# A two-layer transformer block on one core: the order of the first loads, memsets and warm-ups

## The chip, the cores and the metric

The kernel runs on one core of one Trainium2 chip. The metric is the device time of one execution in microseconds. The kernel before was timed three times: 2137.30, 2141.64 and 2145.08 us, so a median of 2141.64 us. One more execution was recorded by the hardware profiler; all rows below come from that one. In the rows PE is the TensorE (matmul), PEld its loading of weights, DVE the VectorE, ACT the ScalarE, POOL the GpSimd engine and SP the SyncE; a q behind an engine's name is its instruction queue, which issues DMAs. L123 is line 123 of the kernel before.

## The reference

Two layers on x of 4 x 512 tokens with 256 features, in float32. Each layer is an attention and a mixture of experts, each behind a layer normalisation and added to x:

```python
x = x + L0_attn(layernorm(x))   # latent attention, 16 heads of 128, no mask
x = x + L0_ffn(layernorm(x))    # 64 experts, the best 8 of a token, and a shared one
x = x + L1_attn(layernorm(x))   # 16 heads of 16, causal, with alibi biases
x = x + L1_ffn(layernorm(x))    # 8 experts of capacity 640, the best 2
```

The change lies in the first of the four. Its core is:

```python
c_kv = lin(h, W_DKV_w, W_DKV_b)                      # 64 features
k = lin(c_kv, W_UK_w, W_UK_b)                        # 16 heads x 128
v = lin(c_kv, W_UV_w, W_UV_b)
c_q = lin(h, W_DQ_w, W_DQ_b)                         # 192 features
q = lin(c_q, W_UQ_w, W_UQ_b)
probs = softmax(einsum('bqhd,bkhd->bhqk', q, k) * scale)
output = lin(einsum('bhqk,bkhd->bqhd', probs, v), W_O_w, W_O_b)
```

## The kernel before

The program is written out by hand for each engine: every engine has its own list of instructions, in order, and semaphores connect the lists. Each of the four parts is one or more blocks, with a barrier of all engines between blocks. The function `latent` is the first block. x lies in on-chip memory throughout, as 16 tiles of 128 tokens; a batch is four tiles.

`latent` works on latents. It multiplies the weights of queries and keys into one matrix for each head ("absorb"), so that a score is a product of the 192 (and a bias) query latents with the 64 key latents. To keep float32 accuracy at the speed of float32r, most operands are split into a high and a low half: ScalarE writes the high half as it copies a product out of the accumulators, and VectorE writes what is left.

For batch 0 the opening runs as follows; for batches 1 to 3 the same jobs are slipped between the heads of the batch before.

- Loads. SyncE issues x of batch 0, w_uq, x of batches 1 to 3 (L326 to L329), then waits for VectorE's memsets (`filled`), then carries the two rows of key biases of each head to where they are used (`load_bias`, L323). Between heads 1 and 2 it clears the buffer of a later stage in device memory by eight stores of zeros (L335). ScalarE issues seven small loads (w_dkv, w_dq and biases, L638), w_uk (L639), w_uv (L640) and w_o (L641). SyncE's queue and ScalarE's queue are the two hardware queues of the profile, q1 and q10.
- Constants. GpSimd sets a row of ones, eps, the identity (L87, L89), zero and one rows of several tiles (L350 to L356), and last the zeros that SyncE stores (L358). VectorE sets rows of `c_first` and `q_low` (L776 to L780) ahead of anything else.
- Normalisation. VectorE takes means and variances (L786, L789), ScalarE the square root (L647), VectorE the reciprocal (L794) and the four normalised tiles (L893).
- Seven `prepare` jobs of batch 0, each into an accumulator bank of its own: TURN0 and TURN1 transpose the normalised tiles (L452) and ScalarE copies them back (L656); LATENT is the product with w_dkv (L468), ROWS the same transposed, in 64-column matmuls (L457, L458), QUERY1 and QUERY2 the product with w_dq (L468); KEYBIAS comes after the absorption. ScalarE copies each (L662, L667, L672, L676), VectorE writes its low half. The TensorE goes from LATENT to QUERY2 without waiting for any of these copies. Before TURN0 it waits for all seven small loads; before the absorption for w_uq and w_uk.
- `absorb`: 64 small matmuls (L476, L477) in four groups, whose results ScalarE, VectorE and GpSimd split.
- Then the 64 heads of the four batches (16 a batch): queries, scores, maximum, exponential, scaling, transposes, mixing. `values` and `bias` (L486, L492) use w_uv and w_o between heads 10 and 14 of batch 0. The means and variances of batches 1 to 3 are taken by VectorE between the first pairs of rows of head 0 and 1 (`statistics` in the loop, L786).

The lists that the change touches begin like this (ScalarE, TensorE, VectorE):

```python
act.wait_ge(consts, 2)            # L740
deviations(0, 1, 0)
act.wait_ge(small_loaded, 16 * 7)
for i in range(KEYBIAS):
    prepare(0, i, banks[2 + i])
...
pe.wait_ge(made, 2)               # L592
pe.wait_ge(consts, 1)
pe.wait_ge(small_loaded, 16 * 7)
...
statistics(0, QT)                 # L889, behind the memsets of L776 to L780
```

Of the kernel before, what the change touches and what calls it, by code (L numbers as in the profile page):

```python
# [18 lines left out]
F32 = mybir.dt.float32  # L19
F32R = mybir.dt.float32r  # L20
U32 = mybir.dt.uint32
ACT = mybir.ActivationFunctionType
AX = mybir.AxisListType

P = 128
# [155 lines left out]
def latent(nc, x, ident, eps, psum, banks, dispatched, ins):  # L181
# [5 lines left out]
    with ExitStack() as ctx:  # L187
# [6 lines left out]
        HG0 = 4  # L194
        PIECES = 7
        scale_q = float(1.0 / np.sqrt(np.float32(HD0)))

# [6 lines left out]
        stats, meanvar = sb("stats", [P, NT, 6]), sb("meanvar", [P, NT, 2])  # L204
        std, rstd = sb("std", [P, NT]), sb("rstd", [P, NT])
        xn, xnT = sb("xn", [P, QT, D]), sb("xnT", [P, DC, S])
# [103 lines left out]
        with nc.Block() as block:  # L310
            @block.sync
            def _(sp):
# [13 lines left out]
                load_x(0)  # L326
                sp.dma_start(w_uq[:, :, :], ins["w_uq"].rearrange("(h p) k -> p h k", p=P)).then_inc(uqk_loaded, 16)
                for b in range(1, B):
                    load_x(b)  # L329
# [14 lines left out]
            @block.gpsimd  # L344
            def _(pool):
                pool.memset(ones_row[:, :], 1.0).then_inc(consts, 1)
                pool.memset(eps[:, :], EPS).then_inc(consts, 1)
# [8 lines left out]
                pool.memset(cq2_ones[SPLIT - 1:SPLIT, :, :].bitcast(F32), 1.0).then_inc(rows_set, 1)  # L356
                pool.wait_ge(rows_set, 2)
                pool.memset(zeros, 0.0).then_inc(zero_set, 1)  # L358

# [45 lines left out]
                copy_query(0)  # L405
                pool.wait_ge(zero_set, 1)
                for g in range(H0 // HG0):
# [26 lines left out]
            def _(pe):  # L434
# [138 lines left out]
                def mixes(k):  # L573
# [16 lines left out]
                    m.then_inc(mixed, 1)  # L590

                pe.wait_ge(made, 2)  # L592
                pe.wait_ge(consts, 1)
                pe.wait_ge(small_loaded, 16 * 7)
# [34 lines left out]
            def _(act):  # L629
# [9 lines left out]
                act.dma_start(w_uk[:, :, :], ins["w_uk"].rearrange("(h p) k -> p h k", p=P)).then_inc(uqk_loaded, 16)  # L639
                act.dma_start(w_uv[:, :, :], ins["w_uv"].rearrange("(h p) k -> p h k", p=P)).then_inc(uvo_loaded, 16)  # L640
                act.dma_start(w_o[:, :, :], ins["w_o"].rearrange("(h p) k -> p h k", p=P)).then_inc(uvo_loaded, 16)  # L641

                def deviations(b, batches, n):

                    act.wait_ge(meanvar_done, QT * (b + batches))
                    at = slice(QT * b, QT * (b + batches))
                    act.activation(std[:, at], meanvar[:, at, 1], ACT.Sqrt, bias=eps[:, 0:1]).then_inc(std_done, 1)  # L647
# [91 lines left out]

                act.wait_ge(consts, 2)  # L740
                deviations(0, 1, 0)
                act.wait_ge(small_loaded, 16 * 7)
                for i in range(KEYBIAS):
                    prepare(0, i, banks[2 + i])
# [30 lines left out]
            def _(dve):  # L775
                dve.memset(c_first[KV:SPLIT, :, :].bitcast(F32), 0.0).then_inc(c_zeroed, 1)  # L776
                dve.wait_ge(c_zeroed, 1)
                dve.memset(c_first[KV:KA, :, :].bitcast(F32), 1.0)
                dve.memset(c_first[SPLIT - 1:SPLIT, :, :].bitcast(F32), 1.0)
                dve.memset(q_low[KV:SPLIT, :, :].bitcast(F32), 0.0).then_inc(filled, 1)  # L780

# [110 lines left out]
                for t in range(QT):  # L892
                    dve.tensor_scalar(xn[:, t, :], x[:, t, :], meanvar[:, t, 0:1], rstd[:, t:t + 1],  # L893
                                      ALU.subtract, ALU.mult).then_inc(normed, 1)
                dve.wait_ge(small_loaded, 16 * 7)
                for i in range(KEYBIAS):
# [1378 lines left out]
```

## Time and profile before

| | us |
|---|---|
| median of three runs | 2141.64 |
| profiled execution, device time | 2136.82 |
| its span, first to last instruction | 2135.2 |
| mean granted TensorE clock | 0.907 |
| busy: PE / DVE / ACT / POOL | 1769.1 / 1116.2 / 890.8 / 717.7 |

The profile's time axis starts at the first instruction. The device time has 1.6 us more than the span. Busy time is the union of an engine's instructions; issuing a DMA and waiting are not counted. The granted clock is given as a share of full speed: 1.00 is 2.4 GHz and 0.50 is 1.2 GHz.

### The profile page before, as it was taken

The numbers are of one execution on the slowest core, as the hardware profiler recorded it, in microseconds if no ns is written. First come the engines' busy times: TensorE is split into PE (matmuls) and PEld (weight loads), VectorE is DVE, ScalarE is ACT, GpSimd is POOL, SyncE is SP. The second block draws the span as 40 slices with busy tenths as digits, with TensorE's granted clock in tenths as the row PEclk, the third lists the DMA queues.
The fourth block names the chain that finished last, engine by engine and source line by source line (L and its number), as shares of the span: only waits on it lengthen the run. The fifth ranks groups of instructions, "written<-read, shape, count | busy, mean of one in ns | idle before, by whom it ended". The sixth has DMA issues, their size and how long they took to land. (4 is left out here: it accounts for less than half of the span.)

```text
span 2135.2 us, 35578 instructions
## 1 busy us (share of the span) xinstructions
PE 1769.1 (83%) x11482; PEld 1462.2 (68%) x11482; DVE 1116.2 (52%) x2691; ACT 890.8 (42%) x1885; POOL 717.7 (34%) x667
## 2 busy tenths in 40 slices
PE   4899999999994599999999995588888740999990
PEld 2678788788874488888888884355555530899980
DVE  2776677777774334443444444376676540535432
ACT  2666676667661223332333221266576420222210
POOL 2444545445543234443444332000000115133326
PEclk8899999999995699999999998698998955999995
DMA  4200000000000222222222210000000013323304
GB/s 133 100 1 2 1 2 2 1 2 1 2 1 1 87 90 89 85 68 93 89 88 73 80 63 11 20 2 2 1 1 1 2 40 110 108 86 106 110 19 130
DMA packets 84126, 101.61 MB, mean 48 GB/s; under 512 B 16734, under 2 KB 60127, under 8 KB 83935
## 3 DMA queue, kind: packets, MB, share of 16 engines
q1 hardware_dynamic: 72477, 83.10, 12.2%
q0 software_dynamic: 4480, 13.64, 2.0%
q10 hardware_dynamic: 7044, 3.43, 0.6%
q8 instruction: 51, 0.84, 0.2%
q14 instruction: 74, 0.61, 0.1%
HBM read 82.55 MB, written 17.32 MB: 47 GB/s over the span
## 5 line engine op out<-in xcount | busy, mean ns | idle before, releaser
L401 POOL TENSOR_TENSOR l_probs<-l_probs,l_inverses 128x512 f32<-128x512 f32 x256 | 260.9, 1042 | 294.1 <-DVE l_inverses L875 294.1
L1323 POOL TENSOR_TENSOR scaled<-gate,weight 128x512 f32<-128x512 f32 x132 | 170.7, 1293 | 330.0 <-ACT gate L1277 330.0
L1356 DVE TENSOR_TENSOR hidden<-psum,scaled 128x512 f32<-128x512 f32 x132 | 91.3, 692 | 345.9 <-POOL scaled L1323 345.9
L1277 ACT ACTIVATE gate<-psum 128x512 f32<-128x512 f32 x132 | 79.0, 599 | 381.8 <-PE psum L1223 381.8
L862 DVE TENSOR_REDUCE l_neg_max<-psum 128x2 f32<-128x1024 f32 x128 | 156.5, 1222 | 81.3 <-PE psum L561 80.9
L1223 PE MATMUL psum<-xT_hi,w_hi 128*128 128x512 f32 x528 | 166.0, 396 | 13.6 <-POOL w_lo L1330 13.5
L721 ACT ACTIVATE l_probs<-psum,l_neg_max 128x512 f32<-128x512 f32 x256 | 175.2, 698 | 1.4 <-DVE l_neg_max L862 1.3
L730 ACT CAST l_probsT_hi<-psum 128x512 fp32r<-128x512 f32 x256 | 139.4, 596 | 74.1 <-PE psum L569 73.9
L868 DVE TENSOR_TENSOR l_probsT_lo<-psum,l_probsT_hi 128x512 fp32r<-128x512 f32 x256 | 163.6, 674 | 12.1 <-ACT l_probsT_hi L730 12.0
L1236 PE MATMUL psum<-w_hi,hidden_hi 128*128 128x256 f32 x528 | 151.7, 287 | 17.2 <-DVE hidden_lo L1361 14.0
L1223 PE MATMUL psum<-xT_lo,w_hi 128*128 128x512 f32 x528 | 164.0, 391 | 0.0
L1223 PE MATMUL psum<-xT_hi,w_lo 128*128 128x512 f32 x528 | 163.5, 391 | 0.0
L569 PE MATMUL psum<-ident,l_probs 128*128 128x128 f32 x1024 | 141.7, 279 | 13.1 <-POOL l_probs L401 12.7
L1236 PE MATMUL psum<-w_hi,hidden_lo 128*128 128x256 f32 x528 | 150.5, 285 | 0.0
L1236 PE MATMUL psum<-w_lo,hidden_hi 128*128 128x256 f32 x528 | 150.4, 285 | 0.0
L569 PEld LDWEIGHTS psum<-ident,l_probs 128*128 128x128 f32 x1024 | 121.8, 143 | 39.1 <-POOL l_probs L401 23.4
L1663 ACT ACTIVATE probs<-neg_scores,neg_max 128x512 f32<-128x512 f32 (+3 forms) x258 | 131.0, 556 | 38.4 <-DVE neg_max L1720 24.1
L583 PE MATMUL psum<-l_probsT_hi,l_c_parts 128*128 128x256 f32 x512 | 146.3, 306 | 0.2 <-DVE l_UT L886 0.2
L1595 PE MATMUL psum<-ident,probs 128*128 128x128 f32 x640 | 110.9, 299 | 32.4 <-DVE probsT L1728 26.5
L1595 PEld LDWEIGHTS psum<-ident,probs 128*128 128x128 f32 x640 | 77.4, 149 | 79.8 <-DVE probsT L1728 44.2
L1720 DVE CUSTOM_DVE_ANT_0 neg_scores<-psum,biases 128x512 f32<-128x512 f32 (+3 forms) x260 | 118.7, 489 | 19.4 <-ACT probs L1663 18.3
L1361 DVE TENSOR_TENSOR hidden_lo<-hidden,hidden_hi 128x512 fp32r<-128x512 f32 x132 | 120.2, 910 | 4.0 <-ACT hidden_hi L1283 3.9
(271 smaller groups left out, 4235.4 us busy)
## 6 DMA issues: line engine op xcount, KB each, us to landing
weight<-comb_dram SPq DMA_DIRECT2D x264, 128.0 KB, 2.8
w<-in_w SPq DMA_DIRECT2D x16, 1024.0 KB, 5.4
w_raw<-in_w_gu SPq DMA_DIRECT2D x33, 256.0 KB, 2.9
dispatched_dram<-l_UT SPq DMA_DIRECT2D x8, 640.0 KB, 6.1
rows<-dispatched_dram SPq DMA_DIRECT2D x8, 640.0 KB, 6.4
returned_dram<-outs POOLq DMA_DIRECT2D x8, 640.0 KB, 3.9
w_raw<-in_w_d SPq DMA_DIRECT2D x33, 128.0 KB, 2.9
x<-in_hidden SPq DMA_DIRECT2D x4, 512.0 KB, 10.9
```

The source lines that it names most:

```text
L401: pool.tensor_tensor(probs[:, q, :], probs[:, q, :], inverses[:, k % 4, i:i + 1].to_broadcast([P, S]), ALU.mult).then_inc(scaled, 1)
L569: m = pe.transpose(ps_t[i][:, c * P:(c + 1) * P], probs[:, 2 * (k % 2) + i, c * P:(c + 1) * P], ident[:, :])
L583: m = pe.matmul(to, c_parts[:, par, c, :], probsT_hi[:, i, c, :], start=(c == 0), stop=(c == QT - 1))
L721: m = act.activation(probs[:, q, :], ps_s[q], ACT.Exp, bias=neg_max[:, k % 4, i:i + 1], accum_out=sums[:, k % 4, i:i + 1])
L730: act.copy(probsT_hi[:, k % 2, :, i * P:(i + 1) * P], ps_t[i].rearrange("p (k n) -> p k n", k=QT)).then_inc(hi_done, 1)
L862: dve.tensor_reduce(neg_max[:, k % 4, :], two, AX.X, ALU.max, negate=True).then_inc(maxed, 1)
L868: dve.tensor_tensor(probsT_lo[:, k % 2, :, at], ps_t[i].rearrange("p (k n) -> p k n", k=QT), probsT_hi[:, k % 2, :, at].bitcast(F32), ALU. ...
L1223: m = pe.matmul(to, w[:, p, at:at + P], xs[:, c, b * S:(b + 1) * S], start=(w is w_hi and xs is xT_hi and c == 0), stop=(w is w_lo and c = ...
L1236: m = pe.matmul(ps_o[b % 2][:, q * D:(q + 1) * D], hs[:, u, q * P:(q + 1) * P], w[:, p, GU:GU + D], start=(first and q % 2 == 0 and j == 0 ...
L1323: pool.tensor_tensor(scaled[:, u, :], gate[:, u, :], weight[:, buffer, :], ALU.mult).then_inc(scaled_done, 1)
L1595: m = pe.transpose(ps_t[k % 2][:, j * P:(j + 1) * P], probs[:, k % 8, j * P:(j + 1) * P], ident[:, :])
L1663: act.activation(probs[:, k % 8, 0:keys(k)], neg_scores[:, k % 8, 0:keys(k)], ACT.Exp, bias=neg_max[:, i:i + 1], scale=-1.0).then_inc(expe ...
```

## The change

The parameter `WARM` and a tile `warm` are new. On SyncE, x of batches 1 to 3 is issued after the first `prepare` job of the TensorE. On GpSimd the zeros are set first instead of last, and a wait further down is for the two copies instead. The TensorE multiplies the zeros by the identity four times before it waits for the small loads. ScalarE no longer issues w_uv and w_o with the other loads, takes a square root of eps as soon as that is set, and issues w_uv and w_o behind its copies of TURN0 and TURN1. VectorE sets its constant rows behind the normalised tiles.

```diff
+        WARM = 4
...
             def _(sp):
...
                 sp.dma_start(w_uq[:, :, :], ins["w_uq"].rearrange("(h p) k -> p h k", p=P)).then_inc(uqk_loaded, 16)
+                sp.wait_ge(side_made, 1)
                 for b in range(1, B):
                     load_x(b)
...
             def _(pool):
+                pool.memset(zeros, 0.0).then_inc(zero_set, 1)
                 pool.memset(ones_row[:, :], 1.0).then_inc(consts, 1)
...
-                pool.wait_ge(rows_set, 2)
-                pool.memset(zeros, 0.0).then_inc(zero_set, 1)
...
                 copy_query(0)
-                pool.wait_ge(zero_set, 1)
+                pool.wait_ge(copied, 2)
...
+                pe.wait_ge(zero_set, 1)
                 pe.wait_ge(made, 2)
+                for _ in range(WARM):
+                    pe.matmul(banks[0], ident[:, :], zeros[:, 0:S], start=True, stop=True)
                 pe.wait_ge(consts, 1)
                 pe.wait_ge(small_loaded, 16 * 7)
...
                 act.dma_start(w_uk[:, :, :], ins["w_uk"].rearrange("(h p) k -> p h k", p=P)).then_inc(uqk_loaded, 16)
-                act.dma_start(w_uv[:, :, :], ins["w_uv"].rearrange("(h p) k -> p h k", p=P)).then_inc(uvo_loaded, 16)
-                act.dma_start(w_o[:, :, :], ins["w_o"].rearrange("(h p) k -> p h k", p=P)).then_inc(uvo_loaded, 16)
...
                 act.wait_ge(consts, 2)
+                act.activation(warm[:, :], eps[:, :], ACT.Sqrt)
                 deviations(0, 1, 0)
                 act.wait_ge(small_loaded, 16 * 7)
-                for i in range(KEYBIAS):
+                for i in (TURN0, TURN1):
+                    prepare(0, i, banks[2 + i])
+                act.dma_start(w_uv[:, :, :], ins["w_uv"].rearrange("(h p) k -> p h k", p=P)).then_inc(uvo_loaded, 16)
+                act.dma_start(w_o[:, :, :], ins["w_o"].rearrange("(h p) k -> p h k", p=P)).then_inc(uvo_loaded, 16)
+                for i in range(LATENT, KEYBIAS):
                     prepare(0, i, banks[2 + i])
...
             def _(dve):
-                dve.memset(c_first[KV:SPLIT, :, :].bitcast(F32), 0.0).then_inc(c_zeroed, 1)
-                dve.wait_ge(c_zeroed, 1)
-                dve.memset(c_first[KV:KA, :, :].bitcast(F32), 1.0)
-                dve.memset(c_first[SPLIT - 1:SPLIT, :, :].bitcast(F32), 1.0)
-                dve.memset(q_low[KV:SPLIT, :, :].bitcast(F32), 0.0).then_inc(filled, 1)
...
                                       ALU.subtract, ALU.mult).then_inc(normed, 1)
+                dve.memset(c_first[KV:SPLIT, :, :].bitcast(F32), 0.0).then_inc(c_zeroed, 1)
+                dve.wait_ge(c_zeroed, 1)
+                dve.memset(c_first[KV:KA, :, :].bitcast(F32), 1.0)
+                dve.memset(c_first[SPLIT - 1:SPLIT, :, :].bitcast(F32), 1.0)
+                dve.memset(q_low[KV:SPLIT, :, :].bitcast(F32), 0.0).then_inc(filled, 1)
                 dve.wait_ge(small_loaded, 16 * 7)
```

## Rows read from the trace of the kernel before

**Rows 1.** Busy by window: stretch, length, busy (instructions) per engine, clock, DMA share, GB/s.

```profile
100.00:600.00 500.00, 488.98 (x2920) 408.94 (x2919) 367.47 (x596) 341.78 (x803) 249.68 (x252) 0.98 0.01 2
```

**Rows 2.** Timeline of the opening: start us, us, engine, line, operation, [idle before, releaser].

```profile
1.98 6.64 SPq L316 DMA_DIRECT2D x<-in_hidden  x3
5.07 0.38 ACTq L639 DMA_DIRECT2D l_w_uk<-in_w_uk  x1
5.48 4.17 ACTq L640 DMA_DIRECT2D l_w_uv<-in_w_uv  x1
6.99 0.36 DVE L789 BATCH_NORM_AGGREGATE l_meanvar<-l_stats 128x2 f32<-128x6 f32 x4
9.67 7.86 ACTq L641 DMA_DIRECT2D l_w_o<-in_w_o  x1
17.62 1.28 ACT L647 ACT_TABLE_LOAD   x1 [17.62 <-issue]
18.92 0.30 ACT L647 ACTIVATE l_std<-l_meanvar,eps 128x4 f32<-128x4 f32 x1
...
20.34 1.94 PE L452 MATMUL psum<-ident,l_xn 128*128 128x128 f32 x8 [20.34 <-DVE l_xn L893]
```

**Rows 3.** The same timeline from the second transpose copy to the absorption.

```profile
22.32 0.59 ACT L656 COPY l_xnT<-psum 128x512 f32<-128x512 f32 x1 [0.21 <-PE psum L452]
...
22.96 3.54 PE L468 MATMUL psum<-l_xnT,l_w_dkv 128*64 128x512 f32 x4 [0.68 <-ACT l_xnT L656]
...
30.62 6.69 PE L468 MATMUL psum<-l_xnT,l_w_dq 128*128 128x512 f32 x8
...
37.24 0.43 PE L476 MATMUL psum<-l_w_uk,l_w_uq 128*128 128x65 f32 x2
```

**Rows 4.** ScalarE's DMA queue, 8.75 to 9.00 and 9.00 to 9.25: packets, MB, share.

```profile
q10 hardware_dynamic: 10, 0.00, 4.9%
...
q10 hardware_dynamic: 72, 0.02, 36.5%
```

**Rows 5.** Timeline of GpSimd's memsets: first, end of the identity, last.

```profile
0.94 0.19 POOL L346 MEMSET l_ones_row<- 1x128 f32 x1 [0.29 <-POOLq L2267]
...
1.55 0.29 POOL L89 TENSOR_SCALAR_AFFINE_SELECT ident<-ident 128x128 f32<-128x128 f32 x1 [0.24 <-POOL ident L87]
...
7.81 1.17 POOL L358 MEMSET l_UT<- 128x1280 f32 x1
```

**Rows 6.** Timeline of the TensorE, the same product for batch 1.

```profile
115.41 1.93 PE L468 MATMUL psum<-l_xnT,l_w_dkv 128*64 128x512 f32 x4
```

**Rows 7.** Busy by window in the opening; the seventh number group is the granted clock.

```profile
22.00:24.00 2.00, 1.32 (x4) 0.42 (x3) 0.00 (x0) 0.69 (x2) 0.00 (x0) 1.00 1.10 348
...
28.00:30.00 2.00, 2.00 (x13) 1.69 (x12) 0.08 (x1) 0.00 (x0) 0.00 (x0) 0.91 0.00 0
...
46.00:48.00 2.00, 0.00 (x0) 0.00 (x0) 1.30 (x6) 0.54 (x3) 0.19 (x1) 0.68 0.00 0
```

**Rows 8.** Timeline of ScalarE, copies of LATENT and QUERY2.

```profile
26.54 0.68 ACT L662 ACTIVATE l_c_second<-psum,l_b_dkv_col 64x512 fp32r<-64x512 f32 x1 [3.63 <-PE psum L468]
...
37.35 0.68 ACT L676 ACTIVATE l_cq<-psum,l_b_dq 64x512 fp32r<-64x512 f32 x1 [2.22 <-PE psum L468]
```

**Rows 9.** Instructions of line L316, the four loads of x.

```profile
DMA to landing us min/median/max: 4.5/10.9/12.0
```

**Rows 10.** DMA issues: tile, queue, operation, count, size, us from issue to landing.

```profile
l_w_o<-in_w_o ACTq DMA_DIRECT2D x1, 2048.0 KB, 16.7
...
l_w_uk<-in_w_uk ACTq DMA_DIRECT2D x1, 520.0 KB, 12.9
```

**Rows 11.** Instructions that read w_uv and w_o: ns min/median/max, first and last start.

```profile
L486 PE MATMUL psum<-l_w_o,l_w_uv x32: 379/379/431, 162.5 to 187.4; 128*64 128x256 f32 x32
```

**Rows 12.** Timeline of VectorE: last of four memsets, first statistics of batch 1.

```profile
4.72 0.91 DVE L780 MEMSET l_q_low<- 33x1024 f32 x1 [0.25 <-issue]
...
65.96 1.07 DVE L786 BATCH_NORM_STATS2 l_stats<-x 128x6 f32<-128x256 f32 x3
```

More of the change, by code:

```diff
@@ L204, in latent @@
         stats, meanvar = sb("stats", [P, NT, 6]), sb("meanvar", [P, NT, 2])
-        std, rstd = sb("std", [P, NT]), sb("rstd", [P, NT])
+        std, rstd, warm = sb("std", [P, NT]), sb("rstd", [P, NT]), sb("warm", [P, 1])
         xn, xnT = sb("xn", [P, QT, D]), sb("xnT", [P, DC, S])
```

## The prediction, on record before the run

> **What bounds the kernel now.** I read the stretches of the program first (busy time by window), then the opening in order of time, then the two DMA queues in quarter microseconds, then the clock. In the middle of the attention the TensorE is the bound: 488.98 us busy of 500 between 100 and 600 [rows 1]. Work that fills an engine like this moves as a block: if it starts earlier by some microseconds, everything behind it, separated by barriers, ends earlier by as much. So the question is only when the first work of the attention starts.
>
> In the opening the last wait is not data. x of batch 0 is there and its last mean and variance is done at 6.99 + 0.36 = 7.35 us, but ScalarE takes its square root at 18.92 us [rows 2]. In between it issues two loads, w_uv (4.17 us) and w_o (7.86 us), and only then loads the square-root table (1.28 us) [rows 2]. Reciprocal and normalisation follow, and the TensorE makes its first transpose at 20.34 us [rows 2]. From there to the first matmul that absorbs the weights (37.24 us) it is a chain of TensorE and ScalarE without long gaps [rows 3]. I price the change against the profiled execution: 2136.8 us, a span of 2135.2 and 1.6 around it. It lies 4.8 us under the median shown, 2141.6; the sum is made against the first and carried to the second.
>
> **Step 1: the first transpose.** Three things must be ready for it now, and I take the latest.
> (a) The normalised rows. With w_uv, w_o and the table out of the way, ScalarE can take the root 0.05 us after 7.35. From the root to the transpose took 20.34 - 18.92 = 1.42 us [rows 2], so 8.8 us. The new warm-up of the table costs a load (1.28 us) and an activation (0.30 us) [rows 2], behind the issue of w_uk (5.07 + 0.38 = 5.45 us [rows 2]): they end at 7.0, hidden behind mean and variance by 0.3 us. Without that cover the root would move by what is missing, of which the first 0.5 us cost nothing, by (b).
> (b) The seven small loads, which the TensorE waits for before any transpose. On ScalarE's queue 10 packets without measurable bytes pass between 8.75 and 9.00 us, then 72 packets with 0.02 MB, some 280 bytes each, which are rows of w_uk [rows 4]. The small loads have ended there; I allow 0.3 us for the report, so 9.3. Up to then the change puts nothing new in front of them, since what it defers stood behind them.
> (c) The four warm-up matmuls. They wait for the zeros, now set first on GpSimd (1.17 us), and for the identity, which took from 0.94 to 1.55 + 0.29 = 1.84 us [rows 5]. That makes 0.94 + 1.17 + 0.90 = 3.0 us. A 128x512 f32 matmul is two records; eight records last 2 x 3.54 = 7.1 us at the pace of [rows 3] and 2 x 1.93 = 3.9 us at that of [rows 6]. They end between 6.9 and 10.1.
> So the transpose starts between 9.3 and 10.1; I take 9.7, which is 10.6 us earlier. Ends: 10.2 and 11.0.
>
> **Step 2: the clock.** The first four records of w_dkv take 3.54 us [rows 3], the same four later 1.93 us with a granted clock of 1.00 [rows 6]. The column of the granted clock prints 1.00 at 22 to 24 us too [rows 7], but the duration says that the engine ran at the lower level, 1.2 GHz: before its first change the column tells nothing. The eight records of w_dq, of the same moving size, last 6.69 us [rows 3]; at the later pace they would last 2 x 1.93 = 3.9 us. So between a warm and a cold array lie 1.6 + 2.8 = 4.4 us before the absorption. How much the warm-up matmuls give is open: after them come 2.6 us of transposes and waits for copies (20.34 to 22.96 [rows 2, 3]), and the rows have the clock fall twice, to a mean of 0.91 between 28 and 30, in the row product with its 64-column matmuls, and to 0.68 between 46 and 48, with the TensorE idle [rows 7]. Bounds: a gain of 4.4, and a loss of 4.1, if the row product, which ran mostly at the upper level from 26.5 to 30.6 [rows 3, 7], lasted twice as long at the lower. I take a gain of 1.0, some two thirds of what the first four records can give, and nothing for the rest: nearest are the two falls. The Trainium skill, "TensorE: Matmul & The Clock Gate", section "What's actually happening", says that the array is throttled by default and that activity lifts the throttle; by that alone all 4.4 us would come back, which the two falls speak against.
>
> **Step 3: the two loads moved into ScalarE's chain.** After the second transpose copy (22.32 + 0.59 - 10.6 = 12.3 us) ScalarE now issues w_uv and w_o, and the copies of four products queue behind them. At their old price of 12.05 us [rows 2] this lasts till 24.4. Who waits? The TensorE writes its products into banks of their own and waits for no copy until the absorption; the last copy before it (w_dq's second half) was at 37.35, so 26.75 now [rows 8]. The three copies ahead of it need no more than 0.7 us each, so ScalarE may be held until 24.7 and pay nothing. At the least the two cost 0.38 us each, as w_uk does [rows 2]. Taken: 0. Beyond 24.7 it costs one for one.
>
> **Step 4: the rest of the edits, all taken at 0.** x of batches 1 to 3 waits for the first transposes: its issue moves from 2 to about 10.7 us. With 6.64 us of issue [rows 2] and at most 12.0 to landing [rows 9] it is there by 29.4; the statistics that read it run at 65.96 [rows 12], so 54 now: 25 us of cover. w_o is issued by 24.4 at the latest, lands 16.7 us later [rows 10] and is first read at 162.5 [rows 11]. w_uk landed 12.9 us after its issue [rows 10], at 18.0, in the company of all the others; it is wanted at 25.6. The four memsets of VectorE (0.91 us and 0.25 between [rows 12], 4.4 together) go behind the normalisation, 9.3 to 13.8; next VectorE waits for the copy of the first product, 26.54 - 10.6 = 15.9 [rows 8]. GpSimd's memsets only change their order and still end at 9.0 [rows 5], with nothing due before 16.
>
> A rule speaks against this step: the Trainium skill, "DMA: Bandwidth & Descriptors", section "Rules for kernel authors", advises to issue a DMA early and wait for it late. By it the deferred loads are a loss; by the rows above each keeps 25 us or more before its reader, so the sum would be the same.
>
> **Sum.** 10.6 + 1.0 = 11.6 us less: 2136.8 - 11.6 = 2125.2 for an execution like the profiled one, and 2141.6 - 11.6 = 2130.0 against the median.
>
> **Rivals.**
> - *The clock stays up* from the warm-up matmuls to the absorption. Then 10.6 + 4.4 = 15.0 less, 2126.6. For it: eight records back to back right ahead. Against: the two falls [rows 7], of which the row product that caused one stays. It is the case to which the rule of the Trainium skill quoted in step 2 leads.
> - *ScalarE is held by w_o.* If its issue returns only when w_o has landed, it lasts 16.7 us [rows 10], behind the 4.17 of w_uv until 12.3 + 4.2 + 16.7 = 33.2. That is 8.5 past 24.7: 3.1 less in all, 2138.5, which is no change that can be told. For it: these issues were 10 to 20 times as long as w_uk's. Against: w_o's issue had ended 8.8 us before it landed (9.67 + 7.86 against 9.67 + 16.7 [rows 2, 10]).
> - *The small loads or the root come later than the queue shows*, so that the change doesn't do what it says. The bound is w_uk's landing, 18.0, behind which none of them can be: then 2.3 less, 2139.3.
> - *Slower: x of batch 1 comes too late.* SyncE now stands in a wait ahead of these loads, and VectorE executes in order: if the rows of batch 1 land after 54.4, its statistics stop the maxima and differences of the first heads behind them, one for one. Above 65.96 the kernel is slower than before; at a landing of 72 it would be 2141.6 + 6 = 2147.6. Against: it needs 61 us from issue to landing where the rows show 12.0 at most [rows 9].
>
> **How the numbers follow.** Runs shown range from 2137.3 to 2145.1, so some 0.3%, 6.4 us, is what can be told from no change. Forecast 0.62; its own range, from 9.9 to 13 us of gain, is 2128 to 2132. Clock rival 0.17, ScalarE held 0.11, nothing removed 0.06, slower 0.04. Both unclear rivals lie inside no change. Range: below, the profiled execution with the clock rival, 2136.8 - 15.0, so 2121; above, the two rivals at 2138.5 and 2139.3, so 2140. The loss by the row product, 10.6 - 4.1 = 6.5 less, lies inside. Faster: 0.62 and 0.17, nearly whole, 0.78; slower 0.04; the same 0.18.
>
> **What would show it.** In the changed profile: the root near 7.4 with its table load before it; eight records on the zeros from 3.0 and the first transpose at 9.3 to 10.1; w_uv and w_o on ScalarE behind the second copy, and the copy of w_dq's second half no later than 0.2 us after the TensorE ends it; the first absorbing matmul at 25 to 26; and the statistics of batch 1 at 54 instead of 65.96. Wrong, if the absorption starts after 31, if ScalarE's idle time before a copy ends on its own issue, or if the attention's later heads are not earlier by what the first one is.

## The result, and the profile after

The changed kernel takes 2133.01 us, median of five runs (2132.55 to 2135.55); five runs of the kernel before lie between 2137.30 and 2145.70. The ratio is 0.9957, interval 0.9940 to 0.9974: 9.2 us less (0.43%), between 5.6 and 12.8. (The two medians of five are 12.1 us apart; the times of the kernel before lie in groups, to which the end of this text comes back.) The forecast was 11.6 less and 2130.0 us, its range 2121 to 2140.

| us | before | after | difference |
|---|---|---|---|
| profiled execution, device time | 2136.8 | 2133.0 | -3.8 |
| first square root | 18.92 | 7.01 | -11.9 |
| first transpose | 20.34 | 9.57 | -10.8 |
| first absorbing matmul | 37.24 | 20.85 | -16.4 |
| head 1, first exponential of its second half | 69.63 | 50.74 | -18.9 |
| first score matmul of head 2 | 70.32 | 53.88 | -16.4 |
| first exponential of head 2 | 75.37 | 61.40 | -14.0 |
| end of the attention's last exponential | 628.54 | 614.38 | -14.2 |
| second part, first cast of expert weights | 716.49 | 703.89 | -12.6 |
| third part, its normalisation begins | 1308.98 | 1296.08 | -12.9 |
| that normalisation lasts | 40.7 | 49.8 | +9.1 |
| fourth part, its normalisation begins | 1713.07 | 1709.43 | -3.6 |

Each row but the first, the loop and the attention's end is a start on the timeline of the profiled execution; the loop of the third part is taken from its first normalised tile to its last copied product. The gain grows to 18.9 us, loses 4.9 of it at head 2, 1.6 in the second part, and 9.1 in one loop of the third part. (Lines of the kernel after differ: L453 is the transposes, L469 the products, L477 the absorption, L596 the warm-up, L649 the square root, L743 the warm-up of the table, L748 and L749 the moved loads, L658 to L678 ScalarE's copies.)

The opening of the kernel after, from its timeline (start us, us, engine, line, operation, [idle before, releaser]), answers to [rows 2, 3, 5, 8]:

```profile
0.94 1.16 POOL L348 MEMSET l_UT<- 128x1280 f32 x1 [0.29 <-POOLq L2274]
...
3.09 6.53 PE L596 MATMUL psum<-l_UT,ident 128*128 128x512 f32 x8 [3.09 <-POOL ident L89]
...
5.07 0.38 ACTq L643 DMA_DIRECT2D l_w_uk<-in_w_uk  x1
...
5.48 1.28 ACT L743 ACT_TABLE_LOAD   x1 [5.48 <-issue]
...
7.01 0.30 ACT L649 ACTIVATE l_std<-l_meanvar,eps 128x4 f32<-128x4 f32 x1
...
9.57 1.06 PE L453 MATMUL psum<-ident,l_xn 128*128 128x128 f32 x8
...
10.68 0.44 ACTq L748 DMA_DIRECT2D l_w_uv<-in_w_uv  x1
...
11.15 3.36 ACTq L749 DMA_DIRECT2D l_w_o<-in_w_o  x1
...
11.42 1.93 PE L469 MATMUL psum<-l_xnT,l_w_dkv 128*64 128x512 f32 x4 [0.79 <-ACT l_xnT L658]
...
14.56 0.68 ACT L664 ACTIVATE l_c_second<-psum,l_b_dkv_col 64x512 fp32r<-64x512 f32 x1 [3.19 <-issue]
...
17.08 3.84 PE L469 MATMUL psum<-l_xnT,l_w_dq 128*128 128x512 f32 x8
...
20.85 0.44 PE L477 MATMUL psum<-l_w_uk,l_w_uq 128*128 128x65 f32 x2
...
20.96 0.68 ACT L678 ACTIVATE l_cq<-psum,l_b_dq 64x512 fp32r<-64x512 f32 x1 [1.17 <-PE psum L469]
```

The square root stands right behind its table and the activation on eps. The eight records on zeros end at 9.62, and the first transpose follows without a gap: the warm-up is now the last of the three things that it waits for. The products run at the 1.93 and 3.84 us that the prediction called warm. From the first transpose to the absorption, 16.90 us have become 11.28: 0.8 less in the transposes and their copies, 2.0 less from the first product to the second, 2.85 less in w_dq.

**What happens at head 2.** SyncE's queue, on the timeline after, then before (the same columns):

```profile
35.59 0.63 SPq L324 DMA_DIRECT2D l_q_low<-l_kb_hi  x1
...
38.16 8.43 SPq L337 DMA_DIRECT2D dispatched_dram<-l_UT  x8
46.64 1.24 SPq L324 DMA_DIRECT2D l_q_low<-l_kb_hi  x1
47.91 1.38 SPq L324 DMA_DIRECT2D l_q_low<-l_kb_lo  x1
```

```profile
51.99 0.64 SPq L323 DMA_DIRECT2D l_q_low<-l_kb_hi  x1
...
54.56 8.42 SPq L335 DMA_DIRECT2D dispatched_dram<-l_UT  x8
63.02 1.25 SPq L323 DMA_DIRECT2D l_q_low<-l_kb_hi  x1
64.32 1.39 SPq L323 DMA_DIRECT2D l_q_low<-l_kb_lo  x1
```

SyncE takes the key-bias rows of heads 0 and 1, then the eight stores of zeros, then the rows of head 2. The view of the DMA issues of the kernel after gives KB each and us from issue to landing, first for 34 to 38.1 us and then for 46 to 48.5 us:

```profile
l_q_low<-l_kb_lo SPq DMA_DIRECT2D x2, 2.0 KB, 1.7
```

```profile
l_q_low<-l_kb_lo SPq DMA_DIRECT2D x1, 2.0 KB, 5.9
```

The same 2 KB take 1.7 us on an empty queue and 5.9 behind the stores, so head 2's second row lands at 47.91 + 5.9 = 53.8. The Trainium skill, "DMA: Bandwidth & Descriptors", section "Queues, rings and completion order", says that on each DMA engine the descriptors of one queue are consumed in the order of the ring; these two landings agree. The TensorE on its timeline, after and before:

```profile
50.43 0.28 PE L584 MATMUL psum<-l_probsT_hi,l_c_parts 128*128 128x256 f32 x1
53.88 0.76 PE L561 MATMUL psum<-l_c_second,l_q_hi 128*128 128x512 f32 x1 [3.17 <-issue]
```

```profile
70.32 0.47 PE L560 MATMUL psum<-l_c_second,l_q_hi 128*128 128x512 f32 x1 [0.51 <-DVE l_q_low L854]
```

After, the TensorE stands idle for 3.17 us and starts with the landing. The row says "issue", because the profile sees no engine that releases it; the landing does. Before, the row says VectorE, which ended 0.5 us earlier, but 64.32 + 5.9 = 70.22: the landing decided there too, just covered by work. In both kernels head 2 starts 18.3 us after the first key-bias row is issued (70.32 - 51.99, 53.88 - 35.59). It is 18.3 us too in no_warm, move_only, memsets_first and move_hold below. So what heads 0 and 1 gained, 2.5 us, is taken back here. The rest of the loss at head 2 goes with the clock, as the busy time by window shows for the kernel after (stretch, length, busy of PE, PEld, DVE, ACT, POOL, granted clock, DMA share, GB/s):

```profile
52.00:54.00 2.00, 0.12 (x1) 0.15 (x1) 1.49 (x7) 0.23 (x2) 1.21 (x2) 0.80 0.10 24
54.00:56.00 2.00, 2.00 (x6) 1.51 (x7) 0.04 (x1) 0.00 (x0) 0.00 (x0) 0.50 0.00 0
...
58.00:60.00 2.00, 2.00 (x10) 1.70 (x9) 0.83 (x3) 0.84 (x2) 1.37 (x2) 0.50 0.00 0
60.00:62.00 2.00, 2.00 (x12) 1.64 (x11) 2.00 (x8) 1.08 (x3) 0.00 (x0) 0.99 0.03 8
...
100.00:600.00 500.00, 488.87 (x2906) 409.34 (x2905) 365.77 (x594) 338.75 (x798) 249.45 (x252) 0.98 0.01 2
```

Behind the idle 3.17 us the clock is at 1.2 GHz for six us. From head 2's first score to its first exponential 5.05 us pass before and 7.52 after. The last line is [rows 1] again, unchanged: from there the attention does move as a block.

**What happens in the third part.** Its preparation is a loop over 16 tiles: VectorE normalises, the TensorE transposes (L146), ScalarE copies, the TensorE multiplies with the weights of the values. Busy time by window inside it, before and after:

```profile
1319.00:1329.00 10.00, 5.70 (x27) 3.88 (x28) 3.07 (x8) 1.49 (x4) 1.61 (x4) 1.00 0.00 0
```

```profile
1306.00:1316.00 10.00, 6.67 (x18) 3.98 (x18) 2.33 (x6) 1.12 (x3) 1.20 (x3) 0.50 0.00 0
```

And the matmuls of the values in the groups of instructions between 1283 and 1347 us, before and after (count, busy us, mean ns, idle):

```profile
L1461 PE MATMUL psum<-w_v,n_xnT 128*128 128x256 f32 x56 | 19.2, 483 | 0.0
```

```profile
L1468 PE MATMUL psum<-w_v,n_xnT 128*128 128x256 f32 x64 | 28.3, 601 | 0.0
```

The loop before ran for a stretch at 2.4 GHz and ScalarE made four copies in ten us; after it stayed at 1.2 GHz nearly throughout, and ScalarE made three. Nothing in this loop was changed.

### The profile page after: what moved, and what is told of

Its sections match the earlier page's. It is cut to its first block and busy times, and to the rows that moved or that the text cites. A ratio compares the mean times of both kernels' runs of the same rounds, so it can differ in the third digit from the quotient of the medians.

```text
span 2131.4 us, 35594 instructions
## 1 busy us (share of the span) xinstructions
PE 1777.9 (83%) x11490; PEld 1468.5 (69%) x11490; DVE 1117.3 (52%) x2691; ACT 890.1 (42%) x1886; POOL 717.2 (34%) x667
## 5 line engine op out<-in xcount | busy, mean ns | idle before, releaser
L870 DVE TENSOR_TENSOR l_probsT_lo<-psum,l_probsT_hi 128x512 fp32r<-128x512 f32 x256 | 163.7, 674 | 11.6 <-ACT l_probsT_hi L732 11.5
L570 PE MATMUL psum<-ident,l_probs 128*128 128x128 f32 x1024 | 141.9, 280 | 12.6 <-POOL l_probs L402 12.2
L1727 DVE CUSTOM_DVE_ANT_0 neg_scores<-psum,biases 128x512 f32<-128x512 f32 (+3 forms) x260 | 118.8, 489 | 19.4 <-ACT probs L1670 18.3
```

The costliest lines, as they stand in the source:

```text
L570: m = pe.transpose(ps_t[i][:, c * P:(c + 1) * P], probs[:, 2 * (k % 2) + i, c * P:(c + 1) * P], ident[:, :])
L870: dve.tensor_tensor(probsT_lo[:, k % 2, :, at], ps_t[i].rearrange("p (k n) -> p k n", k=QT), probsT_hi[:, k % 2, :, at].bitcast(F32), ALU. ...
```

## The experiments

**The warm-up alone (no_warm).**

```diff
-                for _ in range(WARM):
-                    pe.matmul(banks[0], ident[:, :], zeros[:, 0:S], start=True, stop=True)
```

> The changed kernel without its four warm-up matmuls. Theory A: the first transpose is then bound by the small loads, at 9.3 us instead of 9.57, but the TensorE starts at the lower clock: the four records of w_dkv take 3.5 us instead of 1.93, the eight of w_dq 6.7 instead of 3.84, the absorption starts at 9.3 + 16.9 = 26.2 us instead of 20.85, and the attention block ends (first normalised tile of the second part) at 641 to 643 instead of 637.65. Rival B: the warm-up does nothing, the clock rises by the work itself as early; absorption at 20.6, block end at 637.5. Rival C: the clock is lost as in A, but head 2 waits for the stores of zeros anyway, which takes the loss up: absorption at 26.2 and block end within 1 us of 637.65.

Measured: 2128.51 us (2125.15 to 2134.92), ratio 0.9946 (0.9927 to 0.9965). On the TensorE's timeline:

```profile
9.64 1.94 PE L453 MATMUL psum<-ident,l_xn 128*128 128x128 f32 x8 [9.64 <-DVE l_xn L893]
...
12.26 3.67 PE L469 MATMUL psum<-l_xnT,l_w_dkv 128*64 128x512 f32 x4 [0.68 <-ACT l_xnT L656]
...
19.92 5.34 PE L469 MATMUL psum<-l_xnT,l_w_dq 128*128 128x512 f32 x8
25.19 0.44 PE L477 MATMUL psum<-l_w_uk,l_w_uq 128*128 128x65 f32 x2
...
58.21 0.47 PE L561 MATMUL psum<-l_c_second,l_q_hi 128*128 128x512 f32 x1 [1.94 <-issue]
```

That is theory C. The four matmuls are what brings the clock: without them the absorption comes 4.3 us later. But the attention ends only 0.4 us later (614.74 against 614.38). Head 2 waits 1.94 us here, the clock is 1.00 behind it, and 4.3 us of difference have become 1.5 at its first exponential; the rest went over the later heads. In this execution the third part's loop lasted 48.1 us. In whole times the warm-up shows no gain: 2128.51 us without it and 2133.01 with it, in comparisons of their own, whose intervals of the ratio overlap.

**The moved loads, undone (issue_back) and alone on the kernel before (move_only).**

```diff
 # issue_back, on the kernel after; move_only is the reverse, on the kernel before
+                act.dma_start(w_uv[:, :, :], ...)   # behind w_uk again
+                act.dma_start(w_o[:, :, :], ...)
...
-                act.dma_start(w_uv[:, :, :], ...)   # behind the copies of TURN0 and TURN1
-                act.dma_start(w_o[:, :, :], ...)
```

> The changed kernel with w_uv and w_o issued ahead of the square root again, as before; everything else of the change stays. Theory A: these two issues are what held the root. They return when the rows of w_uk have gone, which is at about 13.3 us now that x of batches 1 to 3 doesn't share the engines: root at 13.5 to 14, first transpose at 15 to 15.5, at the lower clock, as the warm-up matmuls lie 5 us back; absorption at about 32, block end at 646 to 648, total 8 to 10 us slower than the changed kernel. Rival B: the order of the loads of x is what counts; then the first transpose is at 9.6 as in the changed kernel and nothing is lost.

> The kernel before with one edit alone: w_uv and w_o issued behind the two transpose copies. No warm-up of table or TensorE, x of batches 1 to 3 and all memsets where they were. Theory A: the root comes at 7.35 + 1.28 = 8.7 us, the first transpose at 10.1, all at the lower clock; absorption at 10.1 + 16.9 = 27.0 against 37.24, block end at 651.8 - 10.2 = 641.6. ScalarE is held by w_o's issue until about 17.5, which nothing waits for. Rival B: the held ScalarE costs: the copy of the first product comes at 17.5 or later and the absorption more than 1 us after 27.

Measured: issue_back 2142.56 us (2139.71 to 2147.40), ratio 1.0009 (0.9994 to 1.0024); move_only 2127.21 us (2125.74 to 2129.20), ratio 0.9944 (0.9925 to 0.9963). ScalarE's timeline, of issue_back and then of move_only:

```profile
9.61 3.40 ACTq L645 DMA_DIRECT2D l_w_o<-in_w_o  x1
13.04 1.28 ACT L745 ACT_TABLE_LOAD   x1 [13.04 <-issue]
...
14.44 0.28 ACT L651 ACTIVATE l_std<-l_meanvar,eps 128x4 f32<-128x4 f32 x1
```

```profile
8.73 0.30 ACT L645 ACTIVATE l_std<-l_meanvar,eps 128x4 f32<-128x4 f32 x1
...
12.55 4.86 ACTq L744 DMA_DIRECT2D l_w_o<-in_w_o  x1
17.45 0.68 ACT L660 ACTIVATE l_c_second<-psum,l_b_dkv_col 64x512 fp32r<-64x512 f32 x1 [4.74 <-issue]
```

With the issues back in front, the root waits for them as before, and the first transpose is at 15.86. The warm-up matmuls then lie 6.6 us back, and w_dkv takes 3.55 us, as in the kernel before. The absorption is at 32.76 and the attention ends at 624.25, so 4.3 of the 14.2 us are left there; the third part's loop, 49.7 us against 40.7 in the kernel before, takes more than that back. With only the move, the transpose is at 10.15, the absorption at 27.02 and the attention's last exponential at 618.36: 10.2 us earlier, all of it from the two lines moved. The time is no longer than that of the whole change, although the attention ends 4 us later: in its profile the third part's loop lasted 40.7 us instead of 49.8. ScalarE stood for 4.74 us ahead of its copy of the first product, and the absorption did not wait for it.

**The zero stores spread (clear_spread).** One store behind the bias rows of each of heads 3 to 10, in place of eight behind those of head 1.

```diff
-                for e in range(E1):
-                    sp.dma_start(dispatched[...], zeros).then_inc(cleared, 16)
                 for hh in range(2, HEADS):
                     sp.wait_ge(scored, 2 * (hh - 2) + 2)
                     load_bias(hh)
+                    if 3 <= hh < 3 + E1:
+                        e = hh - 3
+                        sp.dma_start(dispatched[...], zeros).then_inc(cleared, 16)
```

> The changed kernel with one thing more: the eight stores of zeros are no longer issued in one go between the bias rows of heads 1 and 2, but one behind the bias rows of each of heads 3 to 10. Theory A: in the changed kernel head 2 waits for its bias rows, which land at 53.8 us behind the stores; the TensorE stands idle 3.2 us and then runs at the lower clock until 60. Without it the exponentials of the fifth pair start at about 56.5 instead of 61.4, block end at 633 instead of 637.65, total 4 to 5 us faster than the changed kernel. Rival B: the head waits for something else (the queries' low half, the statistics of later batches on VectorE); then nothing moves by more than 1 us.

Measured: 2129.38 us (2128.66 to 2133.47), ratio 0.9945 (0.9924 to 0.9966). w_dq and head 2 on the TensorE's timeline:

```profile
17.89 6.27 PE L470 MATMUL psum<-l_xnT,l_w_dq 128*128 128x512 f32 x8
...
53.84 0.28 PE L585 MATMUL psum<-l_probsT_hi,l_c_parts 128*128 128x256 f32 x1
54.39 0.50 PE L562 MATMUL psum<-l_c_second,l_q_hi 128*128 128x512 f32 x1 [0.27 <-DVE l_q_low L857]
```

The wait is gone: head 2 starts 15.5 us behind the first bias issue instead of 18.3. In this execution the clock fell in the row product (0.52 between 16 and 18 us), with the warm-up in place and the TensorE busy throughout; w_dq took 6.27 us and the absorption came at 24.09, 3.2 later than in the kernel after. Head 2's first exponential still comes 1.5 us earlier, at 59.87. Two heads on this lead is lost, at a clock of 0.91 between 80 and 100 us (1.00 in the kernel after), and the attention ends at 614.69. The median, 3.6 us under that of the kernel after, fits; alone it would not decide.

**The third part's loop (alibi_burst, alibi_hold).** Both put matmuls on constant data, into an unused bank, into the loop's list: six ahead of it, and in alibi_hold one more behind each tile.

```diff
+    def keep_warm(self, pe, bank, n):
+        for _ in range(n):
+            pe.matmul(bank, self.ident[:, :], self.x[:, 0:2, :].rearrange("p t d -> p (t d)"), start=True, stop=True)
...
+                norm.keep_warm(pe, banks[7], 6)          # both
                 pe.wait_ge(w_loaded, 16)
...
                     m.then_inc(norm.used, 1)
+                    norm.keep_warm(pe, banks[7], 1)      # alibi_hold alone
```

> The changed kernel with six 128x512 f32 matmuls, whose results nobody reads, at the start of the block that prepares the third part (normalisation and values of 16 tiles), where the TensorE is idle for 10 us. Theory A: that loop has two paces, 3.4 us a tile at the lower clock and 2.27 at the upper; in the profile of the kernel before the clock rose for nine of its tiles, in that of the changed kernel for none, which took back 8.8 us. With the burst the loop starts at the upper clock: at least eight tiles at 2.27, loop 8 to 10 us shorter, total 2123 to 2126. Rival B: the pace isn't the clock's doing (copies or semaphores slower): tiles stay at 3.4 us and the total at 2133. Rival C: the clock falls again at once, and the gain is under 3 us.

> As the kernel with the burst, and one more such matmul behind the values of each tile, which lies in the 1 us that the TensorE waits for the next normalised tile. Theory A: the clock stays up over all 16 tiles, 2.3 us a tile, so the loop is 13 x 1.1 = 14 to 16 us shorter than in the changed kernel, total 2117 to 2120. Rival B: the extra matmul (0.9 us at the upper clock, 1.7 at the lower) lengthens each tile by what it takes: total 2133 to 2147.

Measured: alibi_burst 2126.97 us (2118.40 to 2129.61), ratio 0.9932 (0.9910 to 0.9954); alibi_hold 2119.10 us (2115.73 to 2121.45), ratio 0.9906 (0.9874 to 0.9938). The loop by window, of alibi_burst and then of alibi_hold:

```profile
1296.00:1306.00 10.00, 6.18 (x26) 3.87 (x25) 3.63 (x11) 2.13 (x6) 2.28 (x6) 0.83 0.01 2
1306.00:1316.00 10.00, 7.14 (x18) 4.45 (x18) 1.91 (x5) 1.12 (x3) 1.20 (x3) 0.50 0.00 0
```

```profile
1305.40:1315.40 10.00, 9.13 (x35) 5.25 (x34) 3.11 (x9) 1.49 (x4) 1.94 (x5) 1.00 0.00 0
```

In alibi_hold the matmuls of the values, between 1283 and 1347 us as above:

```profile
L1474 PE MATMUL psum<-w_v,n_xnT 128*128 128x256 f32 x64 | 16.6, 382 | 0.0
```

The six ahead lift the clock, and the loop loses it again: 46.8 us, 3.0 less than in the kernel after, which is its theory C. The rest of that run's gain lies elsewhere: from the loop's end to the first statistics of the fourth part its profile has 352.7 us, the kernel after 356.6, and why is not shown. With one matmul in each tile the loop stays at 2.4 GHz: 37.2 us, 12.6 less than in the kernel after, although 44 records of matmul were added. So the pace of this loop is the clock's, and the 9.1 us between the two profiled executions are a loss of clock.

**The small edits, undone (x_early, memsets_first).** In x_early SyncE issues x of batches 1 to 3 without the new wait; in memsets_first VectorE sets its constant rows first again.

```diff
 # x_early
-                sp.wait_ge(side_made, 1)
 # memsets_first: the five lines from dve.memset(c_first[KV:SPLIT, ...]) back to the head of the list
```

> The changed kernel without SyncE's new wait: x of batches 1 to 3 is issued right behind w_uq, as before. Theory A: the order of these loads is worth nothing, since w_uk lands at about 18 instead of 13.25 and the absorption wants it at 20.85, and w_o's issue holds ScalarE until 17.5 instead of 14.5, where the copy of the first product is 3 us late but nobody waits for it before 20.9; first transpose at 9.6, absorption at 20.85, block end at 637.7. Rival B: the late release of ScalarE or the later w_uk delays the absorption by 1 us or more, and the block end with it.

> The changed kernel with VectorE's four memsets ahead of the statistics again. Theory A: VectorE is free at 5.6 instead of 5.29 us, the root comes at 7.35 instead of 7.01, the first transpose still waits for the warm-up matmuls and the small loads, 9.6; absorption 20.85, block end 637.7, no change. Rival B: the 0.35 us appear in the first transpose and all that follows.

Measured: x_early 2133.12 us (2121.63 to 2135.11), ratio 0.9963 (0.9944 to 0.9982); memsets_first 2132.68 us (2125.92 to 2133.94), ratio 0.9967 (0.9949 to 0.9986). First transposes at 9.51 and 9.49, absorptions at 20.79 in both: the two edits are worth nothing, as step 4 had them. memsets_first ended its attention at 610.52, 3.9 us before the kernel after. Head 2 started at the same place, 53.82, behind an idle 1.93 us, but at a clock of 1.00 between 54 and 60. Its first exponential came at 58.51, 2.9 us earlier than after: that is the price of the clock behind head 2's wait, between two executions whose absorptions start within 0.1 us of each other. The time of this profiled execution, 2125.92 us, is 7.1 under that of the kernel after, more than that price, although its loop lasted 49.7 us: from the loop's end to the first statistics of the fourth part it has 353.7 us against 356.6.

**The change with the loop held (before_hold, move_hold, hold_again).** The edits of alibi_hold on the kernel before, on move_only, and on the kernel after once more.

> The kernel before with the six matmuls on constant data ahead of the third part's normalisation loop and one behind each of its tiles, that is with that loop held at the higher clock. Theory A (the time that moves between executions lies in this loop; the opening's gain is about 14 us and the loop gives back part of it): executions about 2133, close together, the loop 37 us as in alibi_hold, attention's end at 628.5; so hold_again, at 2119, is 14 us faster than this one. Theory B (the change is worth only the 9 us that the first comparison measured, and the loop has no part in it): this kernel near 2128, 9 us behind hold_again. Theory C (the clock varies elsewhere too): times spread as widely as the kernel's before, over 5 us.

> The kernel before with only the move of the w_uv and w_o loads, and the third part's loop held as in alibi_hold. Theory A (block end decides once the loop is held; move alone ended attention at 618.4, the whole change at 614.4): about 2123, 4 us behind hold_again and 10 ahead of before_hold. Theory B (the warm-up, the memsets and the deferred loads are worth nothing at the end, since move_only and after were timed alike): equal to hold_again within 1.5 us.

> The same program as alibi_hold, timed beside the others of this call. Theory A: 2117 to 2121, loop 37 us, attention's end 614. Theory B (alibi_hold's loop was a lucky execution): 2126 or more in some executions, loop at 46 us or more in the profile.

Measured: before_hold 2134.07 us (2130.17 to 2138.78), ratio 0.9976 (0.9963 to 0.9989); move_hold 2125.83 us (2120.56 to 2128.62), ratio 0.9933 (0.9913 to 0.9952); hold_again 2118.31 us (2115.49 to 2120.32), ratio 0.9901 (0.9884 to 0.9918). With the loop at 37.0 to 37.1 us in all three, the whole change is worth 2134.07 - 2118.31 = 15.8 us, and 14.0 between the profiled executions (2133.40 and 2119.42), whose attentions end 14.5 apart (628.77 and 614.26). That is before_hold's theory A. The spread of before_hold's times, over 8 us, also fits its theory C: something varies in other places too. move_hold, expected 4 us behind hold_again, is 7.5 behind: three of its times lie at 2120.6 to 2123.4 us and three at 2128.3 to 2128.6. The profiled one is of the second, and its attention ends at 623.4, 5.1 after move_only's. Of that 2.4 us are there at the absorption (29.41 against 27.02): its row product ran at the lower clock, with 10.2 us from the first product to the second where move_only has 7.7, which is the loss that step 2 of the prediction named as its lower bound. Head 2 waited 2.98 us there, and the clock was 0.64 and 0.51 in the four us from 62 on. In move_only, with the same edit, the clock had been low during head 1 (0.50 from 54 to 56 us), so that the TensorE reached head 2 as its rows landed.

**Both losses taken out (best).** The kernel after with the spread stores, and the six and the one in each tile in the normalisation loops of the second, third and fourth part.

```diff
 # clear_spread's edit, and in three loops
+                norm.keep_warm(pe, banks[7], 6)
...
+                    norm.keep_warm(pe, banks[7], 1)
```

> The changed kernel with each zero store issued behind the bias rows of one of heads 3 to 10, and with the six matmuls and one behind each tile in the normalisation loops of the second, third and fourth part alike. Theory A (all three loops run at the lower clock and would be held up by the same filler; the wait of head 2 costs about 4 us): second loop from 35.5 us to some 27, fourth from 31 to some 26, third 37, head 2's start 5 us earlier: 2100 to 2110. Theory B (the second and fourth loop are bound by VectorE or by their loads, and a filler only lengthens each tile): these two loops as long as or longer than 35 and 31 us, and the time 2113 to 2122.

Measured: 2102.79 us (2100.49 to 2103.95), ratio 0.9829 (0.9811 to 0.9848), 30 us under the kernel after. The second part's loop by window, in the kernel after and in best:

```profile
647.65:657.65 10.00, 5.51 (x24) 4.96 (x24) 3.12 (x6) 1.48 (x4) 3.36 (x6) 0.50 0.00 0
```

```profile
645.25:655.25 10.00, 8.02 (x38) 4.26 (x38) 3.98 (x9) 1.49 (x4) 5.41 (x10) 1.00 0.00 0
```

The third part's loop lasts 37.1 us where the kernel after had 49.8. The loops of the second and fourth part, from their first to their last normalised tile, last 26.5 and 25.2 us instead of 35.5 and 31.0; to their last copied product they are 8.3 and 5.0 us shorter. So the loops give some 26 of the 30 us. Head 2 starts at 51.90, 14.7 behind the first bias issue, without a wait. The attention ends 2.4 us earlier than in the kernel after. The second and fourth loop had stood at a clock of 0.50 in the kernel before as well, at the same length; the change had no part in that.

## Why the forecast came out as it did

Sign and range held, and the forecast of 11.6 us lies in the interval of 5.6 to 12.8. But two of its terms were wrong, one on each side; that the sum came closer than its parts is luck.

- *Step 1* held. Predicted 9.3 to 10.1, taken 9.7; measured 9.57. The root came at 7.01 (predicted near 7.4). Of the three conditions, the last was the warm-up (9.62), which took 6.53 us, near the slow end of its two prices. But all three fell within 0.2 us: x_early's first transpose is released at 9.51 by the last small load, near the predicted 9.3, and no_warm's at 9.64 by VectorE's rows, for which 8.8 was predicted. One of the four normalising instructions takes 1.12 us in no_warm, where none took more than 0.41 before. That miss of 0.8 us stayed hidden behind the warm-up.
- *Step 2* was mis-sized. Taken 1.0 us; measured 5.6 (16.90 to 11.28 us), more than its upper bound of 4.4, because transposes and row product gained too. The rival in which the clock stays up is what happened. Of the two falls on which 1.0 rested, the second (0.68 between 46 and 48 us) lies behind the absorption at 37.24 and had no part in this term; it comes again in the kernel after (0.83 between 28 and 30, the TensorE idle). The first, in the row product, comes in no_warm (0.89 between 18 and 20) and not in the kernel after, so there the warm-up removes it. It does not do so every time: with the same opening w_dq took 3.84 or 3.85 us in six profiled kernels, but the clock fell in the row product of clear_spread and best (0.52 and 0.69 between 16 and 18), and w_dq took 6.27 and 5.36. The sentence of the Trainium skill ("TensorE: Matmul & The Clock Gate", "What's actually happening") that activity lifts the throttle agrees with the 3.67 and 1.93 us of w_dkv without and with the four matmuls.
- *Step 3* held: nobody waits for ScalarE. (The absorption predicted "at 25 to 26" came earlier for the reason of step 2.) The two issues took 0.44 and 3.36 us, not 4.17 and 7.86 [rows 2], and the last copy (20.96) stands 0.04 us behind its product. ScalarE did lose 3.19 us ahead of its first copy, by "issue", which the prediction had named as a sign that it was wrong; the TensorE needed no copy by then, so that sign was badly chosen.
- *Step 4* held: the two edits that were undone change nothing at the absorption (20.79 against 20.85), and the first statistics of batch 1 run at 52.2, where 54 was expected.
- *The premise* failed, and it is the larger miss: "everything behind it, separated by barriers, ends earlier by as much." The prediction's own last mark was that later heads must be earlier by what the first one is; the first exponential is 18.0 us earlier, head 2's 14.0. There were two places where the block does not move. Head 2 waits for rows behind the zero stores, at a fixed 18.3 us from the first bias issue; the kernel before already stood at that bound, and [rows 1], on which the premise rests, begins behind it, at 100 us. And the loop of the third part runs at either clock level: the profiled execution lost 9.1 us there, against before. The second part lost 1.6 us more: its first expert weights land later. That goes with the warm-up matmuls (66.1 to 66.3 us from the part's start in kernels with them, 64.7 to 64.9 in those without, the loop being the same), and why was not followed up.

So with that loop held the change is worth some 14 to 16 us. The free comparison shows 9, and the profiles put most of the difference into this loop. Holding it gives the kernel before 4.9 us (2138.98 to 2134.07, beside each other) and the kernel after 14 (2133.01 against 2119.10 and 2118.31, not beside each other). The times of the kernel before lie in groups, mostly around 2137 and 2145 us; that its loop goes both ways there is likely and not shown, as there is no trace of an execution of 2145 us. In all five runs of the kernel after the mean granted clock was 0.900 or 0.901; in x_early nine runs had at most 0.902 and one, at 2121.63 us, 0.910. A loop at the higher level is the likely reason for that one, of which there is no trace either.

What decides which level the loop takes stays open, and with it whether these 9 us are chance or a cost of the change itself. The profiled executions point at a cost. Where nothing holds the loop, it lasted 49.6 to 49.9 us in all five kernels with the four warm-up matmuls (after, issue_back, clear_spread, x_early, memsets_first), and 40.7, 40.7 and 48.1 us in the three without them (before, move_only, no_warm). That is one execution of each, and no run tests it: move_only and no_warm, both without the warm-up, have medians of 2127.2 and 2128.5 us, below those of the five (2129.4 to 2142.6).

## What to carry to other kernels

A gain at the opening is worth what the next fixed distance leaves of it: look along each queue for a transfer that stands behind a bulk one, and compute when it lands before saying that a block moves. Where a loop's mean matmul is clearly longer than the same shape elsewhere (601 ns against 382 here), look at its granted clock. If that is low, a filler matmul in each iteration can shorten the loop (8.3, 12.7 and 5.0 us here, with six more ahead of it), though it adds work to the TensorE. Before a comparison of two kernels, see whether such a loop goes both ways between executions, and hold it still in both. An edit that gains at one place of the opening (the warm-up, 4.3 us at the absorption) may leave nothing at the end: 0.4 us at the end of the attention here.

## What the hardware showed that was not expected

The same DMA issue costs its engine very different times: w_o 7.86 us before, 6.47 in x_early, 4.86 in move_only, 3.36 after, and the three loads of x 6.65 us in x_early where the kernel after issues them later in 1.70. The engine stands still for it. The loops of the second and fourth part stood at a granted clock of 0.50 from end to end, 35.5 and 31.0 us, in the kernels before and after alike; with six matmuls ahead and one more in each tile they ran at 1.00 from their second ten us on. What the six alone lift did not last: in alibi_burst the clock was 0.83 in the loop's first ten us and 0.50 in the next thirty. The clock also fell while the TensorE was busy without a gap: in clear_spread it went to 0.52 between 16 and 18 us, in the row product of 64-column matmuls, busy 2.00 of 2.00 us.
